# Two graph layers on one core: exponentials in their own step, h scaled at the step's end, POOL's norm one step further on

### Which function is being tuned?

```python
h = max(layernorm(x), 0)
h0 = h @ W;  f1, f2 = h0 @ a[:128], h0 @ a[128:]
e = leaky_relu(f1[:, :, None] + f2[:, None, :], 0.2)
att = softmax(where(adj > 0, e, -9e15), axis=1)
x = x + elu(att @ h0)
h = max(layernorm(x), 0)
# e0..e3 = leaky((h * a_k) @ h^T); alpha picks e_k where adj == k+1, else -inf
x = x + sigmoid(alpha) @ h + bias
```

### What does the change do?

ACT takes all four exponentials of a batch in that batch's own step. DVE scales a batch's h at the end of its own step, copies f1 and f2 right behind the second `leaky`, and has its other work in a new order. PE does `features` and the transposes of the rows between the second and the third block of arguments, and all four quarters of a weighing in one step; at the first step of the second layer the weighing stands around the second half of the products. POOL normalises first, loads adj five steps ahead instead of four, and takes the deviation of the batch four steps ahead at the end. In the second layer the watches are moved, and the last batch's two stand behind everything else.

```diff
--- before.py
+++ after.py
@@ -257,18 +257,19 @@
                 if has(t + 1):
                     arguments(t + 1)
                 if EARLY <= s + 3 < 2 * B:
-                    deviation(s + 3)
-                    if s + 4 < B:
-                        load_adj(s + 4)
                     normalise(s + 3)
+                if s + 5 < B:
+                    load_adj(s + 5)
+                if has(u + 2):
+                    high_low(u + 2)
+                if s + 4 < 2 * B:
+                    deviation(s + 4)
                 if t == 0:
                     pool.wait_ge(params_in, 16 * PARAMS)
                     pool.wait_ge(bias_sb, 1)
                     nc.gpsimd.tensor_scalar(bias_less1[:, :], bias_rows[:, :], -1.0, 1.0,
                                             ALU.add, ALU.mult).then_inc(bias_sb, 1)
                     pool.wait_ge(bias_sb, 2)
-                if has(u + 2):
-                    high_low(u + 2)
                 if has(u):
                     rest(u)
 
@@ -418,36 +419,34 @@
                     normalise_early(2)
                 if has(t):
                     leaky(t, 0)
-                if has(t - 1):
-                    scale_h(t - 1)
-                if has(t):
                     leaky(t, 1)
+                if has(t + 1):
+                    features(t + 1)
                 if has(t - 2):
                     add_relu(t - 2)
-                if has(t + 1):
-                    features(t + 1)
+                if has(t - 2) and t >= B:
+                    add_exp(t - 2)
+                if has(u):
+                    leaky_sum(u, 0)
+                    leaky_sum(u, 1)
+                if n < 2 * B:
+                    moments(n)
+                    merge(n)
+                if has(t):
+                    leaky(t, 2)
+                if has(t - 2) and t < B:
+                    add_exp(t - 2)
+                if has(t):
+                    leaky(t, 3)
                 if has(u - 2):
                     result(u - 2)
-                if has(u):
-                    leaky_sum(u, 0)
-                if has(t):
-                    leaky(t, 2)
-                if has(t - 2):
-                    add_exp(t - 2)
-                if n < 2 * B:
-                    moments(n)
-                if has(t):
-                    leaky(t, 3)
-                if n < 2 * B:
-                    merge(n)
-                if has(u):
-                    leaky_sum(u, 1)
-                if has(u + 2):
-                    transposed_parts(u + 2)
                 if s + 2 < 2 * B:
                     penalty(s + 2)
                 if has(u + 2):
                     relu_rows(u + 2)
+                    transposed_parts(u + 2)
+                if has(t):
+                    scale_h(t)
             result(B - 2)
             result(B - 1)
 
@@ -561,35 +560,38 @@
                 t, u = s, s - B
                 if has(t):
                     arguments(t, 0)
-                if has(t - 1):
-                    exponentials(t - 1, 3)
-                if has(t):
                     arguments(t, 1)
-                    exponentials(t, 0)
                 if has(t - 2) and t <= B:
                     outputs(t - 2)
                 if has(t):
-                    arguments(t, 2)
-                    exponentials(t, 1)
+                    exponentials(t, 0)
                 if has(t + 2):
                     features(t + 2)
                 if has(t):
+                    arguments(t, 2)
                     arguments(t, 3)
-                    exponentials(t, 2)
+                    exponentials(t, 1)
                 if has(u):
                     products(u, 0)
-                    watch(u, 0)
                     products(u, 1)
                 if t == 0:
                     act.wait_ge(bias_sb, 1)
+                if u == 0:
+                    outputs(B - 1)
                 if has(u + 2):
                     high(u + 2)
-                if t == B:
-                    outputs(B - 1)
+                if has(t):
+                    exponentials(t, 2)
+                    exponentials(t, 3)
+                if has(u - 1):
+                    watch(u - 1, 1)
+                if has(u) and u < B - 1:
+                    watch(u, 0)
                 if has(u):
                     sigmoids(u, 0)
                     sigmoids(u, 1)
-                    watch(u, 1)
+            watch(B - 1, 0)
+            watch(B - 1, 1)
 
             act.wait_ge(flag_sb, 1)
             with act.If(act.value_load(flag[0:1, 0:1], min_val=0, max_val=1) > 0):
@@ -702,27 +704,26 @@
                 t, u = s, s - B
                 if has(t):
                     arguments(t, 0)
-                if has(t - 2):
-                    weigh(t - 2, 3)
-                if has(t):
                     arguments(t, 1)
-                if has(t):
-                    arguments(t, 2)
                 if has(t + 1):
                     features(t + 1)
-                if has(t):
+                if s + 2 < 2 * B and s <= B:
+                    rows_to_columns(s + 2)
+                if has(t):
+                    arguments(t, 2)
                     arguments(t, 3)
                 if has(u):
                     products(u, 0)
-                    products(u, 1)
-                if s + 2 < 2 * B:
-                    rows_to_columns(s + 2)
                 if has(t - 1):
                     weigh(t - 1, 0)
-                if has(t - 1):
                     weigh(t - 1, 1)
+                if has(u):
+                    products(u, 1)
                 if has(t - 1):
                     weigh(t - 1, 2)
+                    weigh(t - 1, 3)
+                if s + 2 < 2 * B and s > B:
+                    rows_to_columns(s + 2)
                 if has(u - 1):
                     weigh1(u - 1)
```

### What did one profiled run look like?

One profiled execution on the slowest core, in us unless ns is written; L12 is line 12 of the kernel. 1 busy time (PEld: TensorE's weight loads), 2 busy tenths in 40 slices (PEclk: granted clock), 3 DMA queues, 4 the chain that ended last, 5 costly groups with the idle time before them and its releaser, 6 DMA issues.

```text
span 291.5 us, 5993 instructions
## 1 busy us (share of the span) xinstructions
PE 254.9 (87%) x1989; PEld 222.0 (76%) x1989; DVE 228.0 (78%) x609; ACT 210.3 (72%) x371; POOL 221.3 (76%) x352
## 2 busy tenths in 40 slices
PE   1527999989999999999869999999999999999991
PEld 0426888878888888888767878888888888888891
DVE  2745678888889888888994779999999999977441
ACT  2106687777777887777764688888888888888870
POOL 5464789999999999978896639999999888885300
PEclk9999999999999999999997999999999999999999
DMA  5999543344444444310000001111111111100211
GB/s 141 234 235 250 98 60 47 53 66 71 72 74 73 72 76 64 52 30 0 4 0 2 0 2 36 39 37 38 36 39 36 36 38 37 34 23 20 72 38 39
DMA packets 26528, 17.32 MB, mean 59 GB/s; under 512 B 1664, under 2 KB 26496, under 8 KB 26496
## 3 DMA queue, kind: packets, MB, share of 16 engines
q0 software_dynamic: 8448, 8.39, 18.5%
q1 hardware_dynamic: 17616, 8.46, 10.3%
q10 hardware_dynamic: 432, 0.07, 0.1%
HBM read 21.11 MB, written 4.19 MB: 87 GB/s over the span
## 4 chain that ended last, share of the span: by engine, by line
PE 50%; POOL 18%; DVE 14%; issue 8%; ACT 6%; DMA 1%; DVEq 0%; ACTq 0%; POOLq 0%
PE ps L695 18%; PE ps L680 15%; POOL arg L228 12%; PE ps L663 5%; POOL xn L216 5%; PE ps L644 4%; DVE logit L344 4%; ACT logit L504 4%; PE ps L655 3%; DVE hn L339 3%; PE ps L618 2%; DVE stats L298 2%; PE ps L634 2%; DMA rows<-in_x_dram 1%; POOL rstd L204 1%
## 5 line engine op out<-in xcount | busy, mean ns | idle before, releaser
L504 ACT ACTIVATE logit<-ps,f_cols 128x512 f32<-128x512 f32 x64 | 43.9, 686 | 31.3 <-PE ps L644 30.6
L680 PE MATMUL ps<-h_parts,ah_parts 128*128 128x512 f32 x192 | 61.4, 429 | 2.9 <-DVE hn L339 2.4
L655 PE MATMUL ps<-hn,prob 128*128 128x128 f32 x512 | 62.1, 275 | 0.0
L228 POOL TENSOR_SCALAR arg<-pen,f_cols 128x512 f32<-128x512 bf16 x64 | 49.2, 784 | 16.1 <-DVE f_cols L332 8.4
L695 PE MATMUL ps<-h,prob 128*128 128x128 f32 x512 | 59.9, 275 | 0.0
L655 PEld LDWEIGHTS ps<-hn,prob 128*128 128x128 f32 x512 | 59.5, 192 | 0.0
L695 PEld LDWEIGHTS ps<-h,prob 128*128 128x128 f32 x512 | 58.4, 192 | 0.1
L344 DVE CUSTOM_DVE_ANT_0 logit<-ps,logit 128x512 f32<-128x512 f32 x64 | 43.6, 682 | 18.2 <-ACT logit L504 18.2
L644 PE MATMUL ps<-ident,arg 128*128 128x128 f32 x256 | 43.3, 297 | 15.3 <-POOL arg L228 10.2
L216 POOL TENSOR_SCALAR xn<-rows,less_mean,rstd 128x128 f32<-128x128 f32 x116 | 51.6, 455 | 2.6
L380 DVE TENSOR_TENSOR logit<-ps,logit 128x1024 f32<-128x1024 f32 x32 | 38.7, 1209 | 15.9 <-ACT logit L542 15.9
(11 more groups left out here) (54 smaller groups left out, 336.2 us busy)
## 6 DMA issues: line engine op xcount, KB each, us to landing
codes<-in_adj_dram POOLq DMA_DIRECT2D x16, 512.0 KB, 5.8
rows<-in_x_dram SPq DMA_DIRECT2D x16, 256.0 KB, 5.5
out_dram<-res SPq DMA_DIRECT2D x16, 256.0 KB, 2.2
W_ext<-in_L_gnn_W_dram ACTq DMA_DIRECT2D x1, 64.0 KB, 2.7
gate<-in_L_gnn_a_dram SPq DMA_DIRECT2D x4, 0.5 KB, 5.9
bias_rows<-in_L_gnn_bias_dram SPq DMA_DIRECT2D x1, 64.0 KB, 6.4
a_cols<-in_L_gnn_a_dram ACTq DMA_DIRECT2D x2, 0.5 KB, 3.5
```

What stands on the lines that cost most here:

```text
L228: last = nc.gpsimd.tensor_scalar(arg[:, q, c, :], pen[:, q, c, :], f_cols[:, q, c, 0:1], 1.0, ALU.add, ALU.mult)
L504: nc.scalar.activation(logit[:, c, :], ps[:, c % 2, :], ACT.Relu, bias=f_cols[:, b % 2, c, 1:2], scale=4.0).then_inc(relu0, 1)
L655: last = nc.tensor.matmul(psO[:, ci * D:(ci + 1) * D], prob[:, b % 2, c, ci * P:(ci + 1) * P], hn[:, c, :], start=(c == ci == 0), stop=(c ...
L680: nc.tensor.matmul(ps[:, c, :], ah_parts[:, q, left, c * P:(c + 1) * P], h_parts[:, q, right, :], start=(left == right == 0), stop=False, ...
```

### How long did it take before?

| | us |
|---|---|
| time, median of 3 (293.87 to 295.23) | 294.99 |
| the profiled execution | 293.41 |
| its span | 291.5 |
| PE busy | 254.9 (87%) |
| PEld busy | 222.0 (76%) |
| DVE busy | 228.0 (78%) |
| POOL busy | 221.3 (76%) |
| ACT busy | 210.3 (72%) |

### What happened to the run time?

Faster: a run takes 2.9% less time than it did.

The changed kernel takes 285.80 us (median of four, 284.07 to 287.27) where the kernel before takes 294.43 us: a ratio of 0.971, with 0.963 to 0.978 as its 95% interval. The profiled execution of the changed kernel is its longest, 287.27 us with a span of 285.2 us, and that of the kernel before is a short one, 293.41 us; so the two traces differ by 291.5 - 285.2 = 6.3 us and the medians by 8.6 us.

A forecast was written before the change was run, and what follows sets the result against it. An all-engine loop bounded the first layer's step, PE the second layer. Some 9 load steps at 0.45 us and 4 others at about 0.6 gain near 6.5 us, tail and layer change about cancelling: 288.6 us, range 285.5 to 293.0.

The forecast's parts named there:

- the loop that was named there: First layer: a loop over all engines sets the 8.03 us step; cut, it needs about 6.5 us and no longer binds.
- its own 7.58 us: First layer: POOL's own work per step, 8.03 less 0.45 us idle, sets the step while loads are issued.
- the add which waits for oexp: First layer, DVE: the add leaves the way between leaky 0 and the copy, which could come near 89 instead of 90.57.
- a wait of 0.31 us: First layer, PE: features runs right behind the first two transposes, so its 0.31 us wait for hn should go.
- The strongest way to the other side: First layer: DVE-ACT-DVE chain takes 8.2 us, 13 steps lose 0.2 us each, near 298 us; slower by over 0.5%: chance 0.08.
- 6.5 us from the steps: First layer: gain near 6.5 us together, over some 9 steps with a load and 4 without one.
- The steps with a load: First layer: some 9 steps in which POOL issues a load of adj, expected to gain 0.45 us each.
- Those without one: First layer: 4 steps without a load of adj, expected to gain about 0.6 us each.
- PE's 7.36 us: First layer: PE's busy time per 8.03 us step, to set the step after the loads, when POOL has only 6.76 us.
- the second layer: Second layer: PE busy 46.00 of 46.00 us, so moving ACT's watching or DVE's order gains nothing there.
- the change of layers: Layer change: may give back about what the tail loses, as the scaling of the last h no longer waits a step.
- what the end of the kernel loses: Tail: the watch of a batch now stands before the last sigmoids and may cost up to a microsecond.

The follow-up runs named there:

- four parts of the change: Kernel before, plus fourth exponential in its own step, scaling at step's end, whole weighing in one step, features and transposes between second and third argument blocks: 304.19 us.
- six parts of the change: Kernel before with the four parts of the change, the copy of f_cols ahead of the add, and oexp ahead of the first exponential: 296.14 us.
- eight: Kernel before with the six parts of the change, moments and merge ahead of the third leaky, and ACT's high parts earlier at the layer change: 288.39 us.

### Why was the prediction right?

The time, 285.80 us against 294.43, came mostly from the first layer, as predicted, and from the loop that was named there: POOL's arguments, PE's transposes, ACT's Relu, DVE's leaky, scaling and copy of f_cols, and POOL's next arguments. The main cause: DVE scales h at the end of a batch's own step. PE's `features` of a batch writes into the buffer of h that the batch two before it used, and must wait until that one is scaled. Before, the scaling stood behind the first leaky of the following step; features waited 0.31 us for it, and the add and the copy came behind:

```profile
88.33 0.69 DVE L339 TENSOR_TENSOR hn<-ps,inv_total 128x512 f32<-128x512 f32 x1
...
89.96 0.69 DVE L349 SCALAR_TENSOR_TENSOR rows<-ps,rows 128x512 f32<-128x512 f32 x1 [0.33 <-ACT oexp L524]
```

Now the copy from which POOL starts the next arguments comes 1.23 us after the first leaky instead of 3.13, and POOL comes to those arguments 1.21 us after the copy's end. By that the loop alone would need some 7.69 - 1.21 = 6.48 us, an estimate from these rows; 6.5 us were predicted. With the scaling alone put back the changed kernel took 322.43 us; features then waited 1.99 us in each step. That is slower than before the change, for PE then held its third block of arguments back behind features, and in seven of twelve steps the granted clock was 0.82; so 322.43 us overstates what the old place had cost. In the change the step fell from 8.03 us to 7.53 us on average over 12 steps, 6.04 us of the 6.3 us between the two profiled spans.

But the scaling's place does not carry the gain by itself, and the prediction saw only part of what belongs to it.

- That POOL, with the loop cut, would set the step at its own 7.58 us while adj is loaded: nearly right, 7.69 us, with no idle time left. The 7.58 us had been read as a fixed amount of work, and it is not: the four argument instructions grew from 3.13 us to 3.64 us, since they now meet two DVE instructions instead of one, and with POOL's old order they take 2.70 us.
- That the add which waits for oexp held the copy back: right for the kernel before, where the add waited 0.33 us for oexp and the copy came right behind it. With four parts of the change put into that kernel, moving the copy ahead of the add took the step from 8.54 to 7.91 us and the time from 304.19 to 297.12 us. In the changed kernel, where oexp comes earlier, the order of the two is of no account: with the add ahead of the copy again the step stayed at 7.69 us while adj was loaded. The prediction did not see that PE's weighing waits for the add too: with oexp behind the first exponential again, and nothing else undone, the steps settled at 7.91 us and the kernel took 291.24 us.
- PE's new order was credited only with sparing a wait of 0.31 us. It does more: features and the transposes fill the time in which PE waits for the first leaky, and with them put back behind the third and fourth block PE waited 1.08 us there, a step took 8.26 us and the kernel 298.34 us, more than before the change. DVE's moments do the same in its wait for the third block: with six parts of the change put into the kernel before, DVE's moments not among them, a step was 8.00 us, and with them, and ACT's high parts earlier at the layer change, 7.53 us and the kernel 288.39 us.
- POOL's order: the prediction gave it no gain and it has none; with the old one the kernel took 284.83 us.
- The strongest way to the other side, a chain of DVE, ACT and DVE of 8.2 us through the last exponential: from the first leaky to the end of the scaling it measures 6.86 us and does not bind.
- The sizes: 6.5 us from the steps was predicted, 6.04 us came in the profiled execution, but the sum is near by luck, as two misses offset each other. The steps with a load gained 0.35 us each instead of 0.45, as POOL's arguments grew. Those without one gained 0.97 us instead of 0.6: PE's 7.36 us, which was to be their limit, is no fixed amount either, and it was busy for 6.65 us on average in the three of them. From its fourth batch on the second layer gained nothing, as predicted; the change of layers, which was to give back about what the end of the kernel loses, gave 0.32 us together with the three batches behind it, and the end lost 1.20 us. Of that, 0.6 us stand before the last weighing is done, behind the watch that was moved ahead of the sigmoids, and the rest lies behind it and isn't explained.
- The start is the term that was left out. The arguments of batch 3 began at 42.68 us before and at 41.54 us after, but at 39.05 us in the run with POOL's old order and at 39.02 us in the one with the add ahead of the copy. In these PE had its full clock from 32 to 36 us, in the profiled execution of the changed kernel half of it (windows of the changed kernel, then of POOL's old order: stretch, length, busy time of PE, PEld, DVE, ACT and POOL, granted clock, DMA):

```profile
32.00:36.00 4.00, 4.00 (x21) 4.00 (x20) 2.75 (x14) 2.81 (x6) 3.65 (x7) 0.51 0.91 171
```

```profile
32.00:36.00 4.00, 4.00 (x38) 4.00 (x37) 2.12 (x6) 3.67 (x9) 3.83 (x7) 1.00 0.50 84
```

At 0.51 of the clock, the lower of its two levels (1.2 and 2.4 GHz), PE did 21 matmuls in these 4 us, at 1.00 it did 38; and the weighing that begins at 34.23 us, partly at the lower level (0.81 over its length), took 4.55 us where one at 1.00 takes 3.74 us. Executions of the changed kernel lie up to 3.2 us apart, and such a start may be why: the mean granted clock was 0.982 and 0.983 in the two longer ones and 0.985 and 0.996 in the two shorter. But only one of them has a trace, so this isn't shown, nor is it that the 2.8 us by which the median lies below the predicted 288.6 us are this term.

### What carries over to other kernels?

When every engine works through a list of its own and none is full, as here, look for the loop through those lists that sets the period of a step. A buffer that is read late can close such a loop as data do; look at what the first instruction of the next batch waits for, and move that reader to the end of its own batch. Moving it opens holes on the other engines, so each needs other work of the same length to put there: here the move with only some of that work rearranged was slower than no change (304.19 us with four parts of the change, 288.39 us with eight, 294.43 us with none). An engine's busy time in a step is no fixed floor either, as long as its instructions stretch with what runs beside them.

### What did the runs show of the hardware?

POOL's instructions take longer beside some of DVE's. In the changed kernel one argument instruction takes 0.68 us alone:

```profile
80.61 0.68 POOL L228 TENSOR_SCALAR arg<-pen,f_cols 128x512 f32<-128x512 bf16 x1
```

The next two meet DVE's add of oexp to rows, both in SBUF, and the penalty made of the bf16 codes. First DVE's rows, then POOL's:

```profile
81.12 0.71 DVE L356 SCALAR_TENSOR_TENSOR rows<-oexp,rows 128x512 f32<-128x512 f32 x1
...
82.37 0.73 DVE L322 TENSOR_SCALAR pen<-codes 128x2048 bf16<-128x2048 bf16 x1
```

```profile
81.28 1.12 POOL L228 TENSOR_SCALAR arg<-pen,f_cols 128x512 f32<-128x512 bf16 x1
```

```profile
82.38 1.20 POOL L228 TENSOR_SCALAR arg<-pen,f_cols 128x512 f32<-128x512 bf16 x1
```

They take 1.12 and 1.20 us, 0.44 and 0.52 us more than the one without such a neighbour, and begin just behind or with the DVE instruction. The Trainium skill, page "SBUF — State Buffer", section "Who interferes with whom", says that a DVE instruction with two SBUF inputs, or one in a two-port mode such as a tensor_scalar can enter, excludes a GpSimd instruction that reads SBUF, and that the one that starts first keeps the ports to its end; the trace agrees. Where POOL was first, DVE's add was the one to wait: the add takes 0.68 us at the least in this trace, and 1.36 us at the most, at 159.24 us, where a POOL instruction with both inputs in SBUF had been running since 158.77 us.

PE's clock fell in a kernel in which PE waited 2 us in each step and was busy otherwise. With the scaling put back behind the first leaky, PE waited 1.99 us for the scaling in every step. The granted clock, a mean over a stretch of the levels 1.2 and 2.4 GHz, was 0.82 in seven steps of twelve and 0.98 or 0.99 in three, so the waits went with either level; features took 1.87 us in a step of the first kind and 1.13 us in one of the second. A step with the wait alone took 8.87 us; the seven took 10.5 to 10.8 us. In the kernel before, one wait of 2.43 us at the change of layers was followed by 7.96 us at 0.79.
